# Two 3x3 convolutions of a fused image kernel, from copied rows and 128x64 tiles to sixteen 32x32 tiles on the image itself

## The edit

`RowConv` is replaced by `TileConv`. It copies nothing: each matmul takes the 32 channels of one image straight from `xn` (a strided view of four rows) and writes 32 output partitions of a bank, so its tile is 32x32. Four images (row parts of the array) times four `q` (column parts, different image rows) give sixteen tiles. Image `b` runs two taps behind image `b - 1`. The offset convolution uses nine taps for a bank. The step convolution puts ten channels of two neighbouring output rows into one tile, which takes twelve taps (4 x 3) but half as many banks: 16 instead of 32 in a group of images. Its statistics, tanh and store now follow the convolution of all four images. In the offset stage units go over rows of all four images, and the addition of positions moves from GpSimd to VectorE. The weights are laid out anew.

```diff
-class RowConv:
-    BANKS = 4
-    OF_ACT = [((0, 0), 0), ((0, 1), 2), ((0, 2), 4)]
-    OF_DVE = [((0, 3), 0), ((1, 0), 1), ((1, 1), 2), ((1, 2), 3), ((1, 3), 4)]
...
-    def convolve(self, pe, b, u):
-        for dx in range(3):
-            for high in range(2):
-                ins = pe.matmul(self.bank(b, u)[2 * C * high:2 * C * (high + 1), :], self.w[:, dx, :],
-                                self.rows[high][b % 2][:, u * self.UI:(u + 1) * self.UI, dx:dx + W], start=(dx == 0), stop=(dx == 2))
-        ins.then_inc(self.conv_done, 1)
+class TileConv:
+    LAG = 2
...
+    def run(self, pe, used, between):
+        end = self.taps * self.units
+        for at in range(end + self.LAG * (GI - 1)):
+            for b in range(GI):
+                if not 0 <= at - self.LAG * b < end:
+                    continue
+                u, t = divmod(at - self.LAG * b, self.taps)
+                n = GI * u + b
+                r = slice(C * b, C * b + C)
+                dy, dx = divmod(t, 3)
+                if t == 0 and n >= len(self.acc):
+                    pe.wait_ge(used, n - len(self.acc) + 1)
+                for q in range(4):
+                    r0 = PAD + self.row_of(u, q) + dy - 1
+                    ins = pe.matmul(self.bank(n)[C * q:C * q + C, :], self.w[r, t, :],
+                                    self.xn[r, r0:r0 + 3 * self.row_step + 1:self.row_step, PAD + dx - 1:PAD + dx - 1 + W],
+                                    start=(t == 0), stop=(t == self.taps - 1))
+                if t == self.taps - 1:
+                    ins.then_inc(self.conv_done, 1)
+            between(at)
...
 def snake_offsets(nc, k, xn, steps, g):
-        conv = RowConv(s, xn, PAD, PAD, k.w_off2)
+        conv = TileConv(s, xn, k.w_off2, 7, NU, 12, lambda u, q: 8 * UI * u + 2 * q, 8)
+        raw = s.sb("raw", [P, GI, KR, W])
...
+            for half in range(2):
+                sp.wait_ge(tanh_ready, 2 * half + 2)
+                of = slice(2 * half, 2 * half + 2)
                 for q in range(4):
-                    sp.dma_start(steps[:, b, q::4, :], raw[b % 3][32 * q:32 * q + 9, :, :]).then_inc(stored[b % 3], 16)
+                    for odd in range(2):
+                        p0 = C * q + HC * odd
+                        sp.dma_start(steps[:, of, 2 * q + odd::8, :], raw[p0:p0 + Y_CH, of, :, :]).then_inc(stored, 16)
...
+            conv.run(pe, raw_ready, lambda at: None)
+            pe.wait_ge(mean_in, GI)
+            pe.matmul(p_stat[:, 0, :], k.pair_mean, mv[:, :, 0], start=True, stop=True).then_inc(mean_ready, 1)
+            pe.wait_ge(var_in, 1)
+            pe.matmul(p_stat[:, 1, :], k.pair_mean, e[:, :], start=True, stop=True).then_inc(var_ready, 1)
...
+            for b in range(GI):
+                act.activation(raw[:, b, :, :], raw[:, b, :, :], ACT.Tanh, bias=coef[:, 1, b:b + 1], scale=coef[:, 0, b:b + 1]
+                               ).then_inc(tanh_ready, 1)
...
 def dcn_offsets(nc, k, xn, offs, g):
-        conv = RowConv(s, xn, PAD, PAD, k.w_off3)
+        conv = TileConv(s, xn, k.w_off3, 6, NU, 9, lambda u, q: RU * u + q, 4)
...
+            def between(at):
+                u, rest = divmod(at - 18, 9)
+                if rest == 0 and 0 <= u < NU - 1:
+                    mean(u)
+
+            conv.run(pe, sig_ready, between)
+            mean(NU - 1)
...
-            for v in range(GI * NU):
-                x = cm[v // HU % 2][:, v % HU * UI:(v % HU + 1) * UI, :]
-                pool.wait_ge(far_seen, v + 1)
-                pool.tensor_tensor(x, x, pos[:, 0:W].unsqueeze(1).to_broadcast((P, UI, W)), ALU.add).then_inc(placed, 1)
...
+                    dve.wait_ge(far_seen, n + 1)
+                    dve.tensor_tensor(x, x, pos[:, 0:W].unsqueeze(1).to_broadcast((P, UI, W)), ALU.add).then_inc(placed, 1)
```

More of the change, by code:

```diff
@@ L52 @@
 OFFS = GI * 18 + GI
+HC = C // 2
+STEP_CH = 10
 def blur(nc, x, sigma, x1):
@@ L340 @@
     N_PAR = len(VECTORS) + 1
+    FOLDED = ('L2_conv_b_off', 'L2_conv_gn_off_g', 'L2_conv_gn_off_b')
     def __init__(self, nc, ctx):
@@ L350, in __init__ @@
         self.par = s.sb("par", [P, self.N_PAR])
-        self.w_off2 = s.sb("w_off2", [P, 3, 2 * C])
-        self.w_dsc = s.sb("w_dsc", [P, 9, P])
-        self.w_off3 = s.sb("w_off3", [P, 3, 2 * C])
+        self.w_off2 = s.sb("w_off2", [P, 12, C])
+        self.w_dsc = s.sb("w_dsc", [P, 9, 2 * C])
+        self.w_mid = s.sb("w_mid", [P, P])
+        self.w_off3 = s.sb("w_off3", [P, 9, C])
         self.w_dcn = s.sb("w_dcn", [P, 9, P])
@@ L395, in make_weights @@
         s = Space(nc, ctx, "weights")
-        diag = [s.sb(f"diag{i}", [P, 9, P]) for i in range(3)]
+        diag = [s.sb(f"diag{i}", [P, 9, P]) for i in range(4)]
         jobs = [(diag[0], [('L1_conv_proj_weight', 0, 32)], 9), (k.w_scale, [('L1_conv_scale_w', 0, 32)], 1),
-                (diag[1], [('L2_conv_w_off', 0, 18)], 9), (k.w_dsc, [('L2_conv_w_dsc', 0, 32)], 9),
+                (diag[1], [('L2_conv_w_off', 0, 18)], 9), (diag[3], [('L2_conv_w_dsc', 0, 32)], 9),
                 (diag[2], [('L3_conv_offset_w', 0, 18), ('L3_conv_mod_w', 18, 9)], 9), (k.w_dcn, [('L3_conv_weight', 0, 32)], 9)]
@@ L426, in _ @@
                 n = a[name].shape[0]
-                sp.dma_start(rows[i:i + 1, :, 0:n], bass.AP(tensor=a[name].tensor, offset=0, ap=[[0, 1], [0, GI], [1, n]])).then_inc(rows_in, 16)
+                to, of = (rows[i:i + 1, :, 0:n], [[0, 1], [0, GI], [1, n]])
+                if name in k.FOLDED:
+                    to = rows[i:i + 1, :, :].rearrange("v b (f o) -> v (b f) o", f=2)[:, :, 0:STEP_CH]
+                    of = [[0, 1], [0, 2 * GI], [1, STEP_CH]]
+                sp.dma_start(to, bass.AP(tensor=a[name].tensor, offset=0, ap=of)).then_inc(rows_in, 16)
             sp.dma_start(rows[k.N_PAR - 1:k.N_PAR, :, 18:27],
@@ L452, in _ @@
             dve.wait_ge(copied, 1 + len(turns))
[L453 to L459, removed]
+            for q in range(GI):
+                r = slice(C * q, C * q + C)
+                for out_row in range(2):
+                    dy = q - out_row
+                    if 0 <= dy <= 2:
+                        dve.tensor_copy(k.w_gate[r, :, C * out_row:C * out_row + C], diag[0][r, 3 * dy:3 * dy + 3, r])
+                    dve.tensor_copy(k.w_off2[r, 3 * out_row:3 * out_row + 9, HC * out_row:HC * out_row + STEP_CH],
+                                    diag[1][r, :, C * q:C * q + STEP_CH])
+                dve.tensor_copy(k.w_off3[r, :, :], diag[2][r, :, r])
+            for pair in range(2):
+                r = slice(2 * C * pair, 2 * C * pair + 2 * C)
+                dve.tensor_copy(k.w_dsc[r, :, :], diag[3][r, :, r])
+            dve.tensor_copy(k.w_mid[:, :], diag[3][:, 4, :])
         @block.tensor
@@ L572, in _ @@
             link(dve.tensor_scalar(minus_q[:, :, :], minus_q[:, :, :], k.row_one[:, :], k.row_pos[:, :], ALU.mult, ALU.add))
+            pm = k.pair_mean.rearrange("p (b f o) -> p b f o", b=GI, f=2)
+            link(dve.tensor_tensor(pm[:, :, 0, :], pm[:, :, 0, :], pm[:, :, 1, :], ALU.add))
+            link(dve.tensor_scalar(pm[:, :, 0, :], pm[:, :, 0, :], 0.5, None, ALU.mult))
+            link(dve.tensor_copy(pm[:, :, 1, :], pm[:, :, 0, :]))
             for e in range(4):
@@ L612, in _ @@
             divide(index[:, :], 6, 21, number[:, :], k.col6[:, :])
-class RowConv:
-    NI = H // 4
-    UI = BANK // W
-    NU = NI // UI
-    BANKS = 4
-    OF_ACT = [((0, 0), 0), ((0, 1), 2), ((0, 2), 4)]
-    OF_DVE = [((0, 3), 0), ((1, 0), 1), ((1, 1), 2), ((1, 2), 3), ((1, 3), 4)]
[L629 to L633, removed]
-        self.conv_done = s.sem("conv_done")
[L636 to L652, removed]
-    def convolve(self, pe, b, u):
-        for dx in range(3):
-            for high in range(2):
-                ins = pe.matmul(self.bank(b, u)[2 * C * high:2 * C * (high + 1), :], self.w[:, dx, :],
-                                self.rows[high][b % 2][:, u * self.UI:(u + 1) * self.UI, dx:dx + W], start=(dx == 0), stop=(dx == 2))
-        ins.then_inc(self.conv_done, 1)
@@ L662, in act_copy, with __init__, bank @@
-def act_copy(act):
-    return lambda o, i: act.activation(o, i, ACT.Copy)
+class TileConv:
+    LAG = 2
+    def __init__(self, s, xn, w, banks, units, taps, row_of, row_step):
+        self.xn, self.w, self.units, self.taps, self.row_of, self.row_step = xn, w, units, taps, row_of, row_step
+        self.acc = [s.ps(f"acc{i}") for i in range(banks)]
+        self.conv_done = s.sem("conv_done")
+    def bank(self, n):
+        return self.acc[n % len(self.acc)]
+    def run(self, pe, used, between):
[18 more added lines that the diff above has]
+            between(at)
@@ L1089, in snake_offsets @@
 def snake_offsets(nc, k, xn, steps, g):
+    NU = 4
+    UI = 4
+    KR = NU * UI
     with ExitStack() as ctx:
         s = Space(nc, ctx, f"snakeoff{g}")
-        conv = RowConv(s, xn, PAD, PAD, k.w_off2)
-        NU = conv.NU
-        raw = [s.sb(f"raw{i}", [P, conv.NI, W]) for i in range(3)]
```

(203 more changed lines are left out.)

13 lines of the change are left out of this document (removed).

## The computation

```python
x = x + blur(x_normalised)                    # layer 0
x = x + silu(gate * ...)                      # layer 1
# layer 2, "snake": xn = x normalised per image and channel
off = conv3x3(xn, w_off) + b_off              # 32 -> 18 channels, only the first 9 are used below
off = group_norm(off, gamma, beta, groups=9)  # two neighbouring channels form a group
y_off = tanh(off)[:, :9]                      # then cumulated, and used as row offsets of 9 bilinear samples
x = x + relu(group_norm(einsum(samples, w_dsc)))
# layer 3, deformable convolution on the newly normalised xn
offsets = conv3x3(xn, offset_w) + offset_b    # 32 -> 18 channels
mod = sigmoid(conv3x3(xn, mod_w) + mod_b)     # 32 -> 9 channels
out = x + einsum(bilinear(xn, offsets), weight) * mod.mean(channels) + bias
```

## The kernel as it stood

| what | value |
|---|---|
| median of 3 runs | 3163.09 us (3162.28 to 3166.42) |
| span of the profiled execution | 3163.2 us, 86811 instructions |
| TensorE matmuls busy | 2492.2 us (79%), 38693 instructions |
| VectorE busy | 1979.8 us (63%) |
| ScalarE busy | 1766.6 us (56%) |
| GpSimd busy | 1153.4 us (36%) |

### Profiler output for the unedited kernel

The page is one execution under the profiler, slowest core; times in us unless marked ns, Lnnn a source line. Parts: engine busy times, 40 slices in busy tenths (PEclk is TensorE's granted clock), DMA queues, the critical chain, the costliest instruction groups (busy, mean ns, idle before and its releaser), DMA issues. The chain is left out here.

```text
span 3163.2 us, 86811 instructions
## 1 busy us (share of the span) xinstructions
PE 2492.2 (79%) x38693; PEld 1489.5 (47%) x38693; DVE 1979.8 (63%) x2903; ACT 1766.6 (56%) x1863; POOL 1153.4 (36%) x804
## 2 busy tenths in 40 slices
PE   1775990959999529599999909599994386999998
PEld 0773340337777402255555503377773123555555
DVE  5894548735555466377777577455554754777775
ACT  1222545835555458377676658355554674666665
POOL 0330001035555227444444210355551264444442
PEclk7997995979999869699999959799997696999999
DMA  2578605111111442122222251111115321222221
GB/s 57 156 199 134 99 9 212 14 25 30 35 27 26 152 188 56 57 83 83 83 83 83 64 217 16 26 30 32 26 26 186 157 60 53 83 83 84 84 83 61
DMA packets 244229, 257.76 MB, mean 81 GB/s; under 512 B 79572, under 2 KB 174344, under 8 KB 243848
## 3 DMA queue, kind: packets, MB, share of 16 engines
q1 hardware_dynamic: 234632, 218.58, 25.4%
q0 software_dynamic: 9216, 33.56, 2.6%
HBM read 153.52 MB, written 98.57 MB: 80 GB/s over the span
## 5 line engine op out<-in xcount | busy, mean ns | idle before, releaser
L2192 PE MATMUL dense_spread<-dense_cp,kept_spread_yx 32*128 32x512 f32 x2432 | 479.5, 666 | 68.8 <-DVE dense_cp L2351 61.5
L1462 ACT ACTIVATE snake_samp<-snake_s 128x1024 f32<-128x1024 f32 x320 | 321.0, 1023 | 300.6 <-PE snake_s L1392 300.5
L2371 DVE TENSOR_TENSOR dense_hat<-dense_spread,dense_hat 128x1024 f32<-128x1024 f32 x256 | 301.6, 1220 | 247.8 <-PE dense_spread L2192 247.8
L1525 DVE TENSOR_SCALAR snake_hat<-snake_spread 128x1024 f32<-128x1024 f32 x256 | 301.5, 1220 | 205.7 <-PE snake_spread L1370 205.7
L2296 ACT ACTIVATE dense_hat<-dense_spread 128x1024 f32<-128x1024 f32 x256 | 248.8, 1022 | 285.7 <-PE dense_spread L2192 279.5
L1392 PE MATMUL snake_s<-snake_hat,snake_xt 64*64 64x128 f32 x10240 | 338.6, 275 | 19.2 <-ACT snake_samp L1462 19.0
L2316 ACT ACTIVATE dense_samp<-dense_s 128x864 f32<-128x864 f32 (+1 forms) x384 | 299.2, 833 | 78.3 <-PE dense_s L2242 78.1
L2242 PEld LDWEIGHTS dense_s<-dense_hat,dense_xt 64*64 64x64 f32 x11264 | 267.5, 133 | 145.5 <-issue 95.5
L1392 PEld LDWEIGHTS snake_s<-snake_hat,snake_xt 64*64 64x64 f32 x10240 | 286.5, 134 | 85.2 <-issue 42.1
L657 PE MATMUL dcnoff_acc<-dcnoff_low,kept_w_off 128*64 128x512 f32 x384 | 172.7, 604 | 182.7 <-DVE dcnoff_high L647 178.2
L2242 PE MATMUL dense_s<-dense_hat,dense_xt 64*64 64x108 f32 x11264 | 308.4, 257 | 0.5
(11 more groups left out here) (325 smaller groups left out, 4704.8 us busy)
## 6 DMA issues: line engine op xcount, KB each, us to landing
dense_cp<-offs SPq DMA_DIRECT2D x576, 56.0 KB
x<-blur_x SPq DMA_DIRECT2D x16, 1024.0 KB, 5.1
pre<-snake_ob SPq DMA_DIRECT2D x32, 512.0 KB, 3.8
dense_xr<-x SPq DMA_DIRECT2D x64, 256.0 KB, 3.2
out<-dense_xr SPq DMA_DIRECT2D x64, 256.0 KB, 2.5
gateconv_low<-x SPq DMA_DIRECT2D x24, 512.0 KB, 9.5
dense_cp<-offs SPq DMA_DIRECT2D x256, 48.0 KB
offs<-dcnoff_cm SPq DMA_DIRECT2D x64, 144.0 KB
```

The costliest lines, as they stand in the source:

```text
L1462: act.activation(samp[u % 2][:, :, i * MS:(i + 1) * MS, :, :].rearrange("p b m t h -> p b (m t h)"), sample_at(u, i)[:, :, :], ACT.Copy).t ...
L1525: ins = dve.tensor_scalar(strided(hat[u % 2][:, 0:1], GUARD + (4 * tau + 2 * half) * SW * SR, [[8, 2], [SW * SR, 2], [SR, SW], [1, 8]]), s ...
L2192: return pe.matmul(bank[:, :], k.spread_yx[r, kind, :], cp[u % 2][r, tile, :], start=True, stop=True)
L2371: dve.tensor_tensor(h, p_hat[pair][:, :, :].rearrange("p t (r x) -> p (t r) x", x=W), h, ALU.mult).then_inc(main_ready, 1)
```

## A guess before measuring

Barrier-separated stages each count in full, bounded by TensorE's matmuls and their issue. Per group the step stage gains 40 us and the offset stage 22; two groups gain 124, less 3 for set-up: 3045 us, range 3005 to 3115.

## Timing with the edit

Change in run time: -2.2%.

The changed kernel takes 3091.97 us (median, 3089.17 to 3093.03) against 3162.69 us of the kernel before in the same job: ratio 0.9777, 95% interval 0.9764 to 0.9791. It is 70.7 us faster, where 118 were forecast.

What follows compares the result with a forecast made beforehand.

Steps and rivals of the forecast that it cites:

- Both waits for row copies go: Step and offset stages: TensorE's first wait of 13.5 us for row copies in each is removed.
- Sixteen 32x32 tiles run side by side: Step convolution: 1536 instructions, sixteen side by side at 0.44 us, take 42 us, or 47 with the lag.
- The rival: Column tiles reading the same partitions pass two at a time, eight run side by side: 3215 us; chance of slower 0.10.
- 27 to 33 ns assumed from the 64x64 matmuls: Instruction issue: the step stage needs one every 27 ns, which issuing can just keep up; at 33 ns it needs 56 us.
- 53 us for the step convolution, slow clock included: Step convolution: taken as 53 us, between 47 and 56, with the slow clock at its start; 84 us before.
- The term for the slow clock: Start of the step convolution: a slow clock included in the 53 us, without its own figure.
- The store adds 6 us: End of the step stage: the store of all images no longer overlaps, adding an estimated 6 us to the tail.
- The tail ahead of the store: Step stage after the convolution: grows by two tanh pairs less one, 4.1 us.
- The offset stage gains 22 us: Offset stage, each group of images: about 90 us instead of 112.5, a gain of 22.
- the forecast 90: Offset stage: 2304 instructions, 76 us at 33 ns, plus lag, eight means and draining between tile shapes, about 90 us.
- 7 / 8 = 0.9 us for the mean: Offset stage: eight means were given 7 us together, with draining the array between tile shapes counted besides.
- the 33 ns of the sum: Offset stage: 2304 instructions issued at 33 ns each take 76 us, against 63 us of full tiles.

## Afterwards

### Why the prediction was right in direction and range, and where its sum was off

The forecast was 3045 us (3005 to 3115); the kernel took 3092, faster by 71 us instead of 118. The result lies inside the range only because the range was wide: the sum named the right terms, but gave the step convolution, the store and the offset stage each too little time.

**Main cause of the measured gain.** Two things carry it. TensorE no longer waits for the first image's row copies: the step and the offset convolutions begin 0.9 us after the normalised image instead of 12.7 and 13.1, in both groups of four images, 48 us in all. And the step convolution, with two output rows packed into one tile, takes 60.4 us instead of 89.6, 58 us for both groups. Lengthening its banks from twelve to eighteen taps, the number of matmuls that one row in a tile would need, raised the whole kernel to 3140.9 us, so by the count of matmuls about 49 of these 58 us are the packing. 31 us were given back: tanh and store now follow the convolution of all four images, 15.4 us for each group.

**"Both waits for row copies go": right.** With row copies and 128x64 tiles put back in the offset stage alone, the kernel took 3115.6 us, and the row with the copies, 12.3 us long, was back, while the convolution behind it took 98.4 us, only 1.4 us more than in the new form.

**"Sixteen 32x32 tiles run side by side": right.** The rival, that only two of the four column tiles that read the same partitions run together, would have cost an instruction 0.44 us / 8 = 55 ns; six more taps in each bank cost 31.6 ns for each instruction, inside the 27 to 33 ns assumed from the 64x64 matmuls.

**"53 us for the step convolution, slow clock included": 60.4 us.** The term for the slow clock was too small. The prediction gave it no figure of its own; in the kernel before the clock rose 4.3 us after the first matmul. Here it stayed at 0.50 (1.2 GHz) for 13.4 us in the step and 11.3 us in the offset convolution, although TensorE counts as busy for 13.39 of the 13.40 us. The stagger, by which each image starts two taps behind the one before it, did that: in its first 10 us only 97 instructions ran, on four, then eight, then twelve tiles. Without the stagger the clock rose after 2.9 us and the convolution took 50.8 us. With the stagger kept and TensorE busy beforehand the clock was 1.00 from the start, it took 53.7 us, and the whole kernel 3070.7 us: the slow start costs 21 us in all, 6.7 us of it in each step convolution. The 53.7 us at full clock already use up the forecast 53, since the matmuls were issued at 31.6 ns each, nearer the assumed 33 than 27.

**"The store adds 6 us": 11.0 us.** The time from the last tanh to the next stage grew from 12.8 to 23.8 us. The 16 stores of 144 KB run at about 90 GB/s with a DMA share of 0.41. Issuing half of them on a second queue left the gap at 24.7 us and the kernel at 3094.5 us, so the number of queues does not set it; what in the transfers does was not shown. The tail ahead of the store was sized right (4.4 us more against 4.1 forecast).

**"The offset stage gains 22 us": 13.2 us.** From the end of the normalised image to the last mean it took 97.9 us instead of the forecast 90. Two terms were too small: the slow clock again (4.8 us between the convolutions with and without TensorE busy beforehand), and the eight changes from 32x32 tiles to the 128x32 form of the mean. With five of eight means left out the kernel took 3076.2 us, 1.6 us less for each, where the prediction had 7 / 8 = 0.9 us for the mean and little for the draining. Part of this was given back by the other matmuls, 31.8 ns each in that run instead of the 33 ns of the sum.

Clock, tile changes and store make up most of the forecast's excess: in each of the two groups the step convolution was 7.4, the store 5 and the gain of the offset stage 8.8 us worse than the sum had them, 42 of the 47 us for both.

### What to carry to other kernels

Count instructions first: once sixteen small tiles run side by side, time went with their number (about 31.6 ns each here), so filling the tile's columns with a second row paid, while the small tiles alone paid little against two wide ones (97.0 against 98.5 us for the offset convolution). A staggered start has its own price in the clock, so start with the whole array (18 us here) or give TensorE work while it waits (21 us); the two were not tried together. When a stage's results are stored only at its end, ask what the transfer takes on its own, and test whether a second queue helps before counting on it.

### What had not been expected of the hardware

- TensorE busy the whole time did not raise its clock: it stayed at 0.50 for 13.4 us, the first 10 of them with 97 instructions on part of the array, against 2.9 us when all sixteen tiles were used from the first tap.
- A store that left 59% of the DMA share unused (0.41 at 90 GB/s) did not get faster on two queues (0.41 at 87 GB/s).
- Eight instructions of another tile shape between the 32x32 tiles cost 1.5 to 1.6 us of a 10.7 us unit, though they ran for only 1.07 us; that the rest is the array running dry and filling again fits, but no row shows it apart.
